# A gated two-layer decoder block on one core: path sums, experts and attention in two halves of 8 batches, one behind the other

**Profiler page.** How to read it: one execution, slowest core, us unless ns; L and a number is a source line. 1 busy time by engine, 2 the same in 40 slices (tenths; PEclk the granted TensorE clock), 3 DMA queues, 4 the chain that set the end, 5 groups by cost and what they waited for, 6 DMA issues and landing times.

```text
span 555.8 us, 7106 instructions
## 1 busy us (share of the span) xinstructions
PE 380.7 (69%) x2427; PEld 248.6 (45%) x2427; DVE 338.6 (61%) x979; ACT 212.8 (38%) x374; POOL 78.7 (14%) x88
## 2 busy tenths in 40 slices
PE   1696684888880330003996999965668646999996
PEld 0343232444430120001884677734557535666664
DVE  4542366999980688886941428587664255764553
ACT  3286364788871030000912433422555522322221
POOL 9000012344430000000000000004433300000000
PEclk9999695555555585555796899965887676999999
DMA  9989787433555533300009000000000000000001
GB/s 275 381 260 264 183 190 169 146 129 144 159 142 123 148 130 132 128 3 0 2 26 372 14 0 1 2 0 0 2 1 2 2 4 0 2 0 1 1 1 33
DMA packets 36024, 49.62 MB, mean 89 GB/s; under 512 B 4239, under 2 KB 33408, under 8 KB 35600
## 3 DMA queue, kind: packets, MB, share of 16 engines
q1 hardware_dynamic: 35984, 49.12, 29.5%
HBM read 37.94 MB, written 5.88 MB: 79 GB/s over the span
## 4 chain that ended last, share of the span: by engine, by line
PE 42%; DVE 32%; DMA 9%; SPq 5%; issue 5%; ACT 5%; POOL 3%; DVEq 0%; ACTq 0%; POOLq 0%
PE PS L606 10%; SPq L398 5%; PE PS L616 5%; DVE R L1039 4%; DVE mrow L1059 4%; PE PS L578 4%; DMA dist<-CA 4%; PE PS L774 4%; PE PS L776 4%; DVE mrow L1061 3%; PE PS L730 3%; DVE PS L1027 3%; PE PS L495 3%; POOL CA L447 3%; PE PS L502 2%
## 5 line engine op out<-in xcount | busy, mean ns | idle before, releaser
L1127 DVE SCALAR_TENSOR_TENSOR X<-PS,sm,X 128x128 f32<-128x128 f32 x128 | 36.0, 344 | 36.0 <-PE PS L606 35.7
L511 PEld LDWEIGHTS PS<-R,cst 128*128 128x128 f32 x138 | 33.1, 298 | 49.7 <-DVE R L1039 38.8
L436 POOL TENSOR_TENSOR diff<-R 128x188 f32<-128x188 f32 x70 | 34.8, 498 | 115.4 <-DVE PS L1032 114.0
L511 PE MATMUL PS<-R,cst 128*128 128x1 f32 x138 | 38.7, 349 | 16.0 <-DVE R L1039 8.7
L1039 DVE TENSOR_TENSOR_SCAN R<-PS,R 128x188 f32<-128x188 f32 x70 | 42.2, 603 | 5.9 <-ACT R L817 5.8
L447 POOL TENSOR_TENSOR CA<-CA,mrun 112x2000 f32<-112x2000 f32 x8 | 28.2, 3528 | 118.6 <-DVE mrun L1213 118.6
L495 PE MATMUL PS<-CA,cst 128*64 128x376 f32 x128 | 29.3, 539 | 21.5 <-ACT CA L804 12.6
L564 PE MATMUL PS<-HS,cst 128*128 128x456 f32 x4 | 3.4, 1007 | 58.1 <-DVE HS L1071 58.1
L1018 DVE TENSOR_SCALAR CA<-PS,st 128x376 f32<-128x376 f32 x32 | 19.3, 609 | 37.2 <-PE PS L502 25.2
L964 ACT ACTIVATE CA<-PS 128x448 f32<-128x448 f32 x32 | 17.4, 543 | 56.4 <-PE PS L776 53.2
L730 PE MATMUL PS<-cst,CA 112*125 112x112 f32 x128 | 25.3, 368 | 19.8 <-ACT CA L929 19.1
(11 more groups left out here) (178 smaller groups left out, 759.5 us busy)
## 6 DMA issues: line engine op xcount, KB each, us to landing
VM<-in_ctxT SPq DMA_DIRECT2D x8, 752.0 KB, 10.0
CA<-in_ctx SPq DMA_DIRECT2D x1, 6000.0 KB
R<-in_ctx SPq DMA_DIRECT2D x1, 6000.0 KB
dist<-CA SPq DMA_DIRECT2D x32, 165.4 KB
R<-dist SPq DMA_DIRECT2D x7, 661.5 KB, 9.2
VM<-R SPq DMA_DIRECT2D x56, 82.2 KB, 2.2
CA<-in_ctxT SPq DMA_DIRECT2D x4, 752.0 KB, 11.5
VM<-in_ctxT SPq DMA_DIRECT2D x4, 744.0 KB, 8.5
```

Source lines behind the costliest of these rows:

```text
L436: pool.tensor_tensor(slot(diff[:, (t - 1) // 2 % 3], t - 1), Rv[:, t - 1, 1:SW], Rv[:, t - 1, 0:BR], ALU.subtract).then_inc(v_g, 1)
L511: pe.matmul(PS[:, 7, t:t + 1], C("shift"), Rv[:, t, BR:BR + 1], start=True, stop=True).then_inc(w_shift, 1)
L1127: ins = dve.scalar_tensor_tensor(X[:, 4 * th + t, :], PS[:, 6 + th, 128 * t:128 * t + 128], cf[:, 4 * th + t, e:e + 1], X[:, 4 * th + t, : ...
```

**Timings so far.**

| | before |
|---|---|
| median of 3 runs | 558.78 us (556.32 to 560.21) |
| the profiled execution's own time | 557.62 us |
| its span | 555.8 us |
| TensorE matmul busy | 380.7 us (69%) |
| VectorE busy | 338.6 us (61%) |
| ScalarE busy | 212.8 us (38%) |
| GpSimd busy | 78.7 us (14%) |
| mean granted TensorE clock | 0.758 of full speed |

**Reference program.**

```python
x = x + tanh(g_xattn[0]) * align(ctx, layernorm(x))      # per batch: distances 56 x 1500, dynamic time warping,
                                                         # backtracking; sums of the context rows on the path
x = x + tanh(g_ffn[0]) * experts_1(layernorm(x))         # 8 experts 128 -> 256 -> 128, gelu, the best one of the softmax
x = x + tanh(g_xattn[1]) * attention(layernorm(x), ctx)  # 16 heads of 8, 1500 keys, mask over the keys
x = x + tanh(g_ffn[1]) * experts_2(layernorm(x))         # 8 experts, silu(gate) * up, two of the best two groups of four
```

**Change tried.** From the path sums on, the 16 batches run as two halves of 8. The second half's path sums run while the first half goes through its layernorm and routing; the first experts run for the first half (steps 0 to 7), then for the second (8 to 15). Attention goes batch by batch instead of by pairs: one batch has 8 columns of heads, uses one score buffer of two PSUM banks, one bank for the transposed probabilities and one bank for products and their transposes; the exponential alone still takes pairs. The first half's attention is interleaved with expert steps 11 to 15, and the second half's with the first half's normalising, projection, layernorm, routing and the steps 16 to 18 of the second experts. The rest of the second half's work lies between later steps. The online softmax's state enters as an extra column of the scores for the second half, which runs behind the loop over further chunks, and a rescaling goes with it. The output's store is split by halves. The loop over further chunks isn't shown; it is not entered when one chunk is live.

```diff
-            sp.wait_ge(x_ps, 2)
+            sp.wait_ge(x_ps, 1)
             sp.dma_start(W1, w1.rearrange("e c h -> c e h")).then_inc(in_w1, 16)
             sp.dma_start(W2, w2).then_inc(in_w1, 16)
...
+            def shift(b, w):
+                return pool.tensor_tensor(scores_of(b)[:, :, 0:w], scores_of(b)[:, :, 0:w],
...
+            for b in range(8):
+                pool.wait_ge(a_max, b + 1)
+                shift(b, KC).then_inc(a_sub, 1)
...
+            def path_sums(H, c):
+                pe.wait_ge(m_ok, NC * H + c + 1)
+                for b in range(8 * H, 8 * H + 8):
+                    t, h = b // 2, b % 2
+                    last = pe.matmul(PS[64 * h:64 * h + NQ, 5 + H, 128 * (t % 4):128 * (t % 4) + 128],
+                                     Mk[0:KC, c, b, :], nat[H][0:KC, b % 8, c, :],
+                                     start=False, stop=(c == NC - 1), skip_group_check=True)
+                if c == NC - 1:
+                    last.then_inc(x_ps, 1)
...
+            def score_blocks(b, part):
+                for pr in range(2):
+                    for g in (part, 2 + part):
+                        k = 250 * (g % 2) + KC * pr
+                        last = pe.matmul(PS[0:112, 4 + g // 2, k:k + KC], qbd[32 * g:32 * g + 32, b, 2 * pr:2 * pr + 2, :],
+                                         kT[32 * g:32 * g + 32, b, :], start=True, stop=True, tile_position=(32 * g, 0))
+                return last
+            def p_turned(b, r):
+                for i in range(4):
+                    last = pe.transpose(PS[0:KC, 6, 112 * i:112 * i + 112], scores_of(b)[:, 4 * r + i, 0:KC],
+                                        C("ident")[0:112, 0:112])
+                return last
+            def p_times_v(b):
+                for pr in range(2):
+                    for g in range(4):
+                        last = pe.matmul(PS[32 * g:32 * g + VW, 7, 112 * pr:112 * pr + 112], vC[0:KC, b, 2 * g + pr, :],
+                                         pT[0:KC, b % 2, 112 * (2 * g + pr):112 * (2 * g + pr) + 112],
+                                         start=True, stop=True, tile_position=(0, 32 * g))
+                return last
+            def out_turned(b):
+                for pr in range(2):
+                    last = pe.transpose(PS[0:112, 7, 256 + 128 * pr:384 + 128 * pr], avT[:, b % 2, 112 * pr:112 * pr + 112], ident)
+                return last
+            def scores(b, part):
+                if b == 0:
+                    pe.wait_ge(q_sb, 1)
+                elif part == 0:
+                    pe.wait_ge(a_min, b)
+                if part:
+                    pe.wait_ge(a_sa, b + 1)
+                score_blocks(b, part).then_inc(a_s if part else a_sa, 1)
+            def turn_p(b, r):
+                if b + r == 0:
+                    pe.wait_ge(b2_add, 2)
+                else:
+                    pe.wait_ge(a_pT, 2 * b + r)
+                pe.wait_ge(a_exp, b // 2 + 1)
+                p_turned(b, r).then_inc(a_tp, 1)
+            def products(b):
+                pe.wait_ge(a_pT, 2 * b + 2)
+                if b:
+                    pe.wait_ge(a_acc, b)
+                p_times_v(b).then_inc(a_o, 1)
+            def turn_out(b):
+                pe.wait_ge(a_os, b + 1)
+                out_turned(b).then_inc(a_bk, 1)
...
+            for c in range(NC):
+                path_sums(0, c)
             pe.wait_ge(in_nat2, 16)
...
+            transposes(2, 0)
+            for c in range(5, 8):
+                path_sums(1, c)
+            reduced(0)
+            for c in range(8, 10):
+                path_sums(1, c)
+            logits_1(0)
+            for c in range(10, NC):
+                path_sums(1, c)
...
+            hidden_1(0)
+            for j in range(10):
+                hidden_1(j + 1)
+                if j == 1:
+                    transposes(2, 1)
+                if j == 2:
+                    reduced(1)
+                if j == 3:
+                    logits_1(1)
+                if j == 4:
+                    bias_turn(0)
+                if j == 5:
+                    bias(0)
+                    pe.wait_ge(live_r, 1)
                     pe.transpose(PS[0:13, 4, 0:56], sm[0:56, 576:589], C("ident")[0:56, 0:56]).then_inc(live_t, 1)
+                if j == 7:
                     pe.wait_ge(live_f, 1)
                     pe.transpose(PS[0:1, 4, 64:77], sm[0:13, 592:593], C("ident")[0:13, 0:13]).then_inc(live_t, 1)
+                if j == 8:
+                    bias_turn(1)
+                if j == 9:
+                    bias(1)
+                    transposes(3, 0)
+                outputs_of(j)
+            hidden_1(11)
+            queries(0)
+            outputs_of(10)
             pe.wait_ge(live_ok, 1)
...
+            for h in range(12):
+                if h < 8:
+                    scores(h, 0)
+                if h < 3:
+                    hidden_1(12 + h)
+                if 3 <= h < 11:
+                    turn_p(h - 3, 0)
+                if h < 8:
+                    scores(h, 1)
+                if h == 3:
+                    hidden_1(15)
+                if h < 4:
+                    outputs_of(11 + h)
+                if h >= 4:
+                    products(h - 4)
+                if h == 4:
+                    outputs_of(15)
+                if h == 9:
+                    transposes(3, 1)
+                if h == 10:
+                    queries(1)
+                if 3 <= h < 11:
+                    turn_p(h - 3, 1)
+                if h >= 4:
+                    turn_out(h - 4)
+            pe.wait_ge(q_sb, 2)
...
+            for h in range(12):
+                if h < 8:
+                    scores(8 + h, 0)
+                if h == 0:
+                    out_blocks(0)
+                if h == 1:
+                    project_out(0)
+                if 3 <= h < 11:
+                    turn_p(5 + h, 0)
+                if h < 8:
+                    scores(8 + h, 1)
+                if h == 3:
+                    transposes(4, 0)
+                if h >= 4:
+                    products(4 + h)
+                if h == 4:
+                    logits_2(0)
+                if h == 7:
+                    hidden_2(16)
+                if h == 8:
+                    hidden_2(17)
+                    outputs_of(16)
+                if h == 10:
+                    hidden_2(18)
+                    outputs_of(17)
+                if 3 <= h < 11:
+                    turn_p(5 + h, 1)
+                if h >= 4:
+                    turn_out(4 + h)
+            for j in range(18, 4 * NE):
+                if j + 1 < 4 * NE:
+                    hidden_2(j + 1)
+                if j == 18:
+                    out_blocks(1)
+                if j == 19:
+                    project_out(1)
+                if j == 20:
+                    transposes(4, 1)
+                if j == 21:
+                    logits_2(1)
+                outputs_of(j)
...
+            def exp_pair(p, w):
+                act.wait_ge(a_sub, 2 * p + 2)
+                S2 = sS[p % 3][0:112].rearrange("p b g k -> p (b g) k")[:, :, 0:w]
+                act.activation(S2, S2, ACT.Exp).then_inc(a_exp, 1)
...
+                edges(0, c)
...
+                gelu(j)
+            exp_pair(0, KC)
+            gelu(14)
+            copy_p(0, 0)
+            copy_p(0, 1)
+            gelu(15)
+            copy_p(1, 0)
+            copy_out(0)
+            copy_p(1, 1)
+            exp_pair(1, KC)
...
+            def cut_scores(b, key):
+                return dve.tensor_tensor(scores_of(b).rearrange("p (i x) k -> p i x k", i=2)[:, :, :, 0:KC],
+                                         PS[0:112, 4:6, 0:500].rearrange("p i (x k) -> p i x k", k=KC),
+                                         cap[0:112, bass.ds(key, KC)][:, None, None, :].to_broadcast([112, 2, 4, KC]), ALU.min)
+            def state_column(b):
+                return dve.tensor_copy(scores_of(b)[:, :, KC], mrun[0:112, b, :])
+            def row_max(b, w):
+                return dve.tensor_reduce(mrun[0:112, b, :], scores_of(b)[:, :, 0:w], AX, ALU.max)
+            def rescaled(b):
+                return dve.tensor_tensor(acc[0:112, b], acc[0:112, b],
+                                         PS[0:112, 7, 224:232][:, :, None].to_broadcast([112, 8, VW]), ALU.mult)
+            def summed(b):
+                a = acc[0:112, b].rearrange("p (g k) v -> p g k v", k=2)
+                return dve.tensor_tensor(a, a, turned(), ALU.add)
+            def capped(b):
+                dve.wait_ge(a_s, b + 1)
+                if b >= 6:
+                    dve.wait_ge(a_tp, 4 * (b // 2 - 2))
+                cut_scores(b, (NC - 1) * KC).then_inc(a_min, 1)
+                w = KC
+                if b >= 8:
+                    w = KC + 1
+                    state_column(b).then_inc(a_col, 1)
+                    dve.wait_ge(a_col, b - 7)
+                dve.wait_ge(a_min, b + 1)
```

(279 more changed lines are left out.)

840 lines of the change are left out of this document (335 added, 505 removed).

**Estimate beforehand.** TensorE was taken as the engine to fill from 289 us: experts from 293, steps 0 to 10 to 337, first eight batches to 396, second to 449, fourteen steps to 516, addition and store to 523 us; 8 in 10 between 507 and 541.

**Outcome.** Slower: a run takes 4.0% more time than it did.

The kernel after takes 580.1 us (median of 4 runs, 578.05 to 583.38) against 558.1 us: ratio 1.040, interval 1.035 to 1.046. It is 4% slower, where 523 us was forecast. Times are medians; a run more than 1.5% longer than the fastest of its kernel counts as slow and is left out, which happened to two of the four runs of experiment 4 alone.

The account below looks back on a forecast made before the run.

Parts of the forecast that it names:

- mostly idle: Normalising, projection, layernorm and routing after attention, 40 us up to 489.5, said to leave TensorE mostly idle, a gap to fill.
- TensorE needs about 3 per batch: Interleaved attention: TensorE work of about 3 us per batch, from 14.6/20 of 4.65 us, within steps of some 3.6 us.
- The first eight batches: First half's attention: 12 interleaved steps of some 3.6 us and five expert steps, 16 us, from 337 to 396.
- The second eight batches: Second half's attention with more VectorE work: 12 x 4.4 = 53 us, ending at 449.
- The last expert steps: Fourteen steps of the second experts at 4.8 us, from 449 to 516.
- hide: Second half's projection, layernorm and routing add no time, lying among the fourteen second-expert steps that end at 516.
- The way to the other side: Fixed orders and single buffers make all 24 interleaved steps 6.5 us: 36 us go back, near 559; slower by over 1%: 0.03.
- the start: Weights' load (8.2 us) and first routing hide under the second half's path sums, so the experts start near 293.
- Steps 0 to 10: First experts: 11 x 3.3 = 36 us plus about 8 for masks and routing on VectorE, ending at 337.

Follow-up runs that it names:

- experiment 4: Kernel after with expert steps 11 to 15 ahead of the first half's attention, and that half's scores in all four row groups: 582.1 and 576.0 us.

**Why the prediction was wrong.**

The main cause of the 22 us of loss is that attention, cut into single batches and run between other work, became dearer on the engine that was to be filled: TensorE spends 84.3 us on the same number of attention instructions as the kernel before, which spends 52.0. In the changed part TensorE's waits fell by only 4 us, from 49.6 to 45.6, while its work rose by 26 (attention 32 more, the rest 6 less), from 247.7 to 273.6: 297.3 us became 319.2. Two parts of this price were lowered on the chip. With keys and queries in bfloat16, which shortens the scores on TensorE from 32.1 to 13.1 us and leaves the order as it is, the changed kernel took 568.8 us in place of 580.1. With 41 us of idle matmuls added to the attention loops, which lifted the granted clock there from 0.5 to 0.61 up to 0.87 to 1.00, it took 571.5 us, and attention's instructions 59.6. With both it took 566.0: 14 of the 22 us. What holds the other 8 us is not shown.

The gaps to be filled were also smaller than I read them, and they stayed. The forecast takes 35 us off, and with TensorE's work unchanged all of it had to come from TensorE's 49.6 us of waits, so that some 14 would be left (an estimate from these two numbers). I wrote that the 40 us behind the attention leave TensorE "mostly idle", but it was busy there for 30.65 of 40 us in the kernel before:

```profile
450.00:490.00 40.00, 30.65 (x126) 21.46 (x127) 26.78 (x91) 11.21 (x18) 0.00 (x0) 0.74 0.00 1
```

So of the 57 us between forecast and measurement 26 are dearer work and 31 are waits that weren't filled. With bfloat16 scores the changed part still waits 51.0 us. Why the waits stay is only partly shown, by the drain between the halves (below).

- **The step that failed: "TensorE needs about 3 per batch",** in interleaved steps of 3.6 us. I took it from a stretch of attention before (14.6 of 20 us busy, 4.65 us a batch, which makes 3.4 and not 3) and carried it over as if it didn't depend on how attention is cut. It measured 84.3 / 16 = 5.3 us. The scores went from all four 32-row groups of the array at once to two, and from 16 matmuls in a run to 4. At half clock four score matmuls cost 0.49 us with four groups in a run (1.95 / 4), 0.73 with two groups in a run (2.94 / 4, from the kernel before with only that changed, which took 561.1 us, 3 us more), and 1.11 with two groups in pieces. The diff showed both: `for g in (part, 2 + part)`, and a wait between the parts. Where the interleaving of the first half was taken out, going back to four groups for that half's scores brought the time from 585.6 to 589.6 us down to 582.1 and 576.0 in two runs: the sign is clear, the size isn't. The bfloat16 run shows what the scores cost, not how that splits between groups and pieces. The Trainium skill, "TensorEngine Tiling (Array Packing)", Key Properties, says that a change of the tiling mode drains TensorE; the 0.38 us per piece agree with it, though no run here separates that from other costs of a piece.
- **The clock.** The forecast took its pace from a stretch with a granted clock of 0.76 and had no term for the clock. It fell to half: from 368 to 372 us TensorE was busy only 1.8 of 4 us, the clock followed, and it stayed at 0.50 up to 468 us, also where TensorE was busy 23.0 of 24 us; only behind the matmul of the second half's queries (128 x 512, 2.0 us at 404.8) did it rise for a short time (0.90 from 408 to 412 us). It rose again from 468 us, when eight instructions of the experts' 128 x 128 x 448 matmuls ran in a row. In the kernel before it came back to full behind runs of 16 transposes (0.50 from 400 to 404 us, 1.00 from 408 to 412), once in every two pairs of batches. The idle matmuls show what the clock cost: of the 32.3 us by which attention became dearer on TensorE, 24.7 went away with them. The Trainium skill, "TensorE: Matmul & The Clock Gate", Part 1, "What's actually happening", says that the clock is set by how busy TensorE has been recently; the fall after a wait agrees with it, the stretch of 23.0 of 24 us at half clock does not come out of that sentence alone.
- **The first eight batches: 59 us forecast, 68 measured** (343.5 to 411.7), with the experts' steps 11 to 15 among them; TensorE was busy 56.5 of them. With these steps put ahead of the attention the kernel took 586.9 us, 7 more; so the interleaving gained 7 of the 16 us that the steps take. Eight batches alone, with the second half's layernorm and queries, then took 61 us, against 37 (74.4 / 2) in the kernel before.
- **The second eight batches: 53 us forecast, 77 measured** (411.7 to 488.6). I had let the 12 steps run at one pace. Between the halves attention drained and filled anew: 25.6 us, with TensorE busy 15.1. Then came steps that TensorE bounds at half clock. TensorE's work alone, 60.5 us, is more than the 53 us, and 17 us of waits come on top.
- **The last expert steps: 14 of them in 67 us forecast, 84 us measured** (488.6 to 572.3, with 14 hidden layers and 15 output groups left: 14 x 3.0 + 15 x 1.8 = 69). I had the second half's projection, layernorm and routing "hide" here. The pace of 4.8 us a step was right, but it is TensorE's own pace, so nothing of TensorE can hide in it. The rows of this stretch show 8.5 us of such work, the last batch's products and transposes among it, and about 5 us of waits. From the last scores to the end it took 110 to 113 us in the changed kernel and in every variant of it, so nothing that was tried shortened this stretch.
- **The way to the other side that I named** was single buffers and fixed orders, at 6.5 us for a step. The sum that I gave for it doesn't come out: 24 x 6.5 = 156 us is 44 above the 112 us that the forecast has for these steps, and not 36. The 24 steps took 145 us, 6 us each, so the size was near, and I gave it too small a chance. The reason I named is only partly shown. With the price on TensorE taken away (attention 46.6 us, all own work 17 us less than before) the kernel was still 1.6% slower than before. One order, the routing ahead of the last batch's cut, was tried: moving it behind gained nothing, neither alone (584.8 us in place of 580.1, with 233.9 and 232.6 us from the first scores to the end) nor with bfloat16 scores and the idle matmuls (568.2 against 566.0). Which of the single buffers, the drain between the halves, the last expert steps or the idle matmuls themselves hold the last 8 us stays open.
- **What was right:** the start. The weights' load and the first routing do hide under the second half's path sums; the first output group starts at 294.7, against 308.3. Steps 0 to 10 then ended at 343.5, 6 us later than the 337 forecast.

**What to carry to other kernels.**

Before interleaving work into the gaps of an engine, price the interleaved form itself: here the same matmuls cost more when they lost neighbours in other row groups, ran in short pieces, or left the clock at half (84.3 us against 52.0), and an engine that is to be filled can't hide its own work. Count work and waits of the engine to be filled separately, stage by stage: here the waits were 50 of 297 us, and 26 us of dearer work outweighed the 4 us that came off them. A stage that is run twice in halves also drains and fills twice (25.6 us here, with TensorE busy 15.1).

**What the runs showed of the hardware.**

- The granted clock and the busy share part. After the change TensorE was busy 23.04 of 24 us (437 to 461) at a clock of 0.50, in short score matmuls, products and transposes; with full-array matmuls of 128 x 512 added to the attention loops it was busy 22.55 us of the same stretch, at 0.91. These matmuls are 41 us of added work, and the kernel was 9 us faster with them.
- Two row groups in place of four raise a run of 16 score matmuls from 1.95 to 2.94 us at half clock, 1.5 times and not twice. In the kernel after, where the same 16 run in pieces of 4 between other work, they take 4 x 1.11 = 4.44 us.
